# Two GpSimd instructions per norm root, one expert layer issued earlier, routing pieces a step later

## The chip, the cores and the metric

The kernel runs on one core of one Trainium2 chip. The metric is device time in microseconds (us). The engines are TensorE (PE: matrix products; PEld is its weight load), VectorE (DVE), ScalarE (ACT), GpSimd (POOL) and SyncE (SP, which here only issues DMAs). The engines run side by side, each through its own list of instructions in order, and wait for each other by semaphores.

## The reference

Two layers over x of 2 x 1024 x 128, fp32, a layer norm (no gain, no bias) after every residual:

```
x = layernorm(x + attention(x))          # 16 heads of 64, softmax
x = layernorm(x + channel_mix(x))        # sigmoid(r) * (relu(k)^2 @ W_v), token shift
x = layernorm(x + sign_attention(x))     # 16 heads of 8, causal sigmoid
x = layernorm(x + experts(x))            # 8 experts, top 1, capacity 256 a expert

def _layernorm(x, axis=-1, eps=1e-05):
    m = jnp.mean(x, axis=axis, keepdims=True)
    v = jnp.var(x, axis=axis, keepdims=True)
    return (x - m) / jnp.sqrt(v + eps)
```

The experts compute h = relu(x_e W1 + b1) and h W2 + b2; a router chooses one expert a token and weighs its row by the gate, and a token beyond an expert's capacity gets nothing.

## The kernel before

The program has four stages: the softmax attention; a **mixing stage** (output projection, first norm, channel mix, second norm); the sigmoid attention; and the **expert stage** with the third norm's last half and the fourth norm. The 2048 tokens are handled in the last three stages as four groups (`GROUPS`) of 4 blocks (`GB`) of 128 tokens. All order is written out by hand: each engine's block lists calls, and calls are issued in that order.

**The norm.** For a group, VectorE takes mean and variance of its 4 blocks (`norm_statistics`, L449 and L452), GpSimd makes 1/sqrt(variance + eps) of a 128x4 tile (`norm_root`, L465 to L475), and VectorE applies it (`norm_apply`, L483). In `norm_root` an addition and a power are followed by four small instructions, one Newton step; each waits for the semaphore of the one before, and only the last tells VectorE. There are 16 roots: norms 1 and 2 in the mixing stage (8 roots), norm 3 for groups 0 and 1 in the sigmoid attention and for groups 2 and 3 in the expert stage, norm 4 in the expert stage. In the mixing stage VectorE's list interleaves the groups: `residual1(g)`, `apply1(g)`, `mix(g)`, `activate_key(g)`, `residual2(g)`, `apply2(g)`, `split_low(g)`; TensorE's list has projections (L741), transposes (L750, L774), and the channel mix's products (L756, L758, L766), which read what these calls write.

**The sigmoid attention** has 8 passes (s) of 9 tiles (t). TensorE issues the scores of a tile, and two tiles (`BEHIND`) later its weighted sum (`weigh`, L889), which needs ACT's sigmoid (L962) and, on diagonal tiles, VectorE's mask (L1084). After the last tile two weighted sums are left: tile 7 (`NT - 2`) and tile 8 (`NT - 1`). Pieces of the routing of groups 0 and 1 are spread over the last passes.

**The expert stage** has 32 steps: step = 8 g + x is expert x on group g. In a step TensorE issues the first layer of the next step (`hidden`, L1396 to L1400) and the second layer of this one (`output`, L1408); ACT applies relu (L1469); VectorE adds the weighted result to y (`combine`, four instructions at L1604). Between the steps lie the pieces for later groups, at a step that the lists name: `turn_x3` (L1340), `router` (L1349), `turn_logits` (L1355) on TensorE at steps `at`, `at+1`, `at+2`; `choose_logits`, `choose_expert` (L1510 to L1527) on VectorE at `at+3`; `exponentials` (L1439) on ACT and `scale` (L1533 to L1545), `accumulate` on VectorE at `at+4`; for group 2 `at` is 4, for group 3 it is 9. The next group's `places` and `turn_gx` (L1375) come at x = 2, `low_part` and `weigh` (L1577, L1567 to L1572) at x = 4, `turn_weight` (L1380) at x = 5 and `bias` (L1385), `begin` (L1592) at x = 7. The fourth norm of the group before is `statistics4` at x = 1 and `apply4` at x = 7; for the last group both follow step 31.

In the expert stage the call `hidden(0)` stands first in `tensor_program`, after both left-over weighted sums; then come `bias(0)` and a wait until VectorE has read the attention's accumulator (`acc_read[1]`, L1103), and `hidden(1)`.

Of the kernel before, what the change touches and what calls it, by code (L numbers as in the profile page):

```python
# [13 lines left out]
P = 128  # L14
# [419 lines left out]
def norm_buffers(sb, sem, name):  # L434
# [4 lines left out]
            "square": [sb(f"{name}_square{n}", [P, GB]) for n in range(2)],  # L439
            "inverse": [sb(f"{name}_inverse{n}", [P, GB]) for n in range(2)],  # L440
            "stats_ready": sem(f"{name}_stats_ready"), "variance_ready": sem(f"{name}_variance_ready"),
            "root_steps": sem(f"{name}_root_steps"), "inverse_ready": sem(f"{name}_inverse_ready")}
# [12 lines left out]
ROOT_STEPS = 5  # L455


def norm_root(nc, pool, norm, g, minus_half):

    shifted, square, inverse = norm["shifted"][g % 2], norm["square"][g % 2], norm["inverse"][g % 2]
    done, before = norm["root_steps"], g * ROOT_STEPS
# [55 lines left out]
def mix_and_sigmoid_attention(nc, psum, x_rows, wo, w_o_loaded, w_rkv, columns, sign_v, choices, z_t, y3, acc_read, x3_ready, norm3, minus_half, experts, last_part_in):  # L519
# [6 lines left out]
    with ExitStack() as ctx:  # L526
# [207 lines left out]
        def _(pe):  # L734
# [174 lines left out]
            for t in range(NT - BEHIND, NT):  # L909
                weigh(QUADS - 1, t)  # L910
# [303 lines left out]
def mixture_of_experts(nc, psum, experts, z_t, y3, acc_read, x3_ready, norm3, minus_half, out, spare, ctx):  # L1214
# [171 lines left out]

    def tensor_program(pe):
        def hidden(step):

            g, x = step // E1, step % E1  # L1390
            if x == 0:
                pe.wait_ge(gxt_high, g + 1)
            if step >= 2:
                pe.wait_ge(hid_ready, step - 1)
            at, w = hidden_bank[step % 2], slice(x * P, (x + 1) * P)
            pe.matmul(at, w1_hi[:, w], gxt_hi[g % 2][:, :], start=True, stop=False)  # L1396
            pe.matmul(at, w1_lo[:, w], gxt_hi[g % 2][:, :], start=False, stop=False)
            if x == 0:
                pe.wait_ge(gxt_ready, g + 1)
# [15 lines left out]
        for step in range(GROUPS * E1):  # L1415
            g, x = step // E1, step % E1
            if step + 1 < GROUPS * E1:
                hidden(step + 1)
# [316 lines left out]
```

## Time and profile before

| | |
|---|---|
| median of 3 runs | 654.36 us (652.73 to 655.0) |
| profiled execution | 653.15 us |
| its span, first to last instruction | 651.1 us |
| mean granted TensorE clock | 0.964 of full speed |
| busy share of the span | PE 90%, DVE 67%, ACT 69%, POOL 21% |

The profile is one execution. The time of the profiled execution is 2.05 us longer than its span. The shares are means over stages with different limits; the mixing stage lies between 365.78 and 424.88 us, the sigmoid attention from there to 568.95, the expert stage behind it.

### The profile page before, as it was taken

Reading aid. Unit: us, or ns where it says so; the run is one execution under the profiler, and the core shown is the slowest. Engines: PE = TensorE matmul, PEld = TensorE weight load, DVE = VectorE, ACT = ScalarE, POOL = GpSimd, SP = SyncE. Lnnn points to the kernel's source line nnn. Section 1 sums busy time; section 2 is a strip of 40 time slices with the busy share of each in tenths; the row PEclk is TensorE's granted clock in tenths of the full one; section 3 lists DMA queues with packets and bytes.
Section 4 is the critical chain, followed back from the end, with each engine's and each line's share of the span. In section 5 each row is a group of like instructions: output and inputs, shape, how many; then the busy total and the mean of one; then the engine's idle time right before and its main releaser. Section 6 shows DMA issues by size and latency. Waiting matters only on the chain. (4 is left out here: it accounts for less than half of the span.)

```text
span 651.1 us, 12171 instructions
## 1 busy us (share of the span) xinstructions
PE 583.4 (90%) x4427; PEld 350.8 (54%) x4427; DVE 434.0 (67%) x1238; ACT 447.4 (69%) x797; POOL 136.4 (21%) x366
## 2 busy tenths in 40 slices
PE   5799999999999999999988786479999999888893
PEld 4565565655565566655545785333333333367773
DVE  3677766677766776677744286645565667696986
ACT  4677878788787877878855032269999999923331
POOL 0011111110111111111112142202343453330112
PEclk9899999999999999999989998669999999998998
DMA  5000000000000000000001202000000000000000
GB/s 197 1 2 1 0 2 2 2 2 1 1 2 1 1 1 1 2 2 1 2 2 68 91 1 68 0 2 1 1 2 2 1 1 2 3 1 1 17 18 32
DMA packets 4442, 8.66 MB, mean 13 GB/s; under 512 B 896, under 2 KB 2976, under 8 KB 4128
## 3 DMA queue, kind: packets, MB, share of 16 engines
q1 hardware_dynamic: 4384, 7.90, 3.5%
q8 instruction: 35, 0.57, 0.3%
q14 instruction: 23, 0.19, 0.1%
HBM read 6.85 MB, written 1.05 MB: 12 GB/s over the span
## 5 line engine op out<-in xcount | busy, mean ns | idle before, releaser
L298 ACT ACTIVATE a_e<-a_e,a_min 128x1024 f32<-128x1024 f32 (+7 forms) x256 | 195.4, 765 | 37.8 <-DVE a_min L356 37.0
L356 DVE CUSTOM_DVE_ANT_0 a_e<-psum,a_masks 128x1024 f32<-128x1024 f32 (+7 forms) x256 | 179.9, 754 | 40.9 <-PE psum L209 40.9
L224 PE MATMUL psum<-a_e,a_vs 128*64 128x512 f32 (+3 forms) x768 | 142.7, 499 | 5.0 <-POOL a_vs L421 4.2
L962 ACT ACTIVATE z_t<-psum 128x1024 f32<-128x1024 f32 x144 | 135.6, 1043 | 9.2 <-PE psum L831 8.2
L421 POOL TENSOR_TENSOR a_vs<-a_v,a_rec 128x128 f32<-128x128 f32 x128 | 52.1, 407 | 299.4 <-DVE a_rec L364 209.1
L224 PEld LDWEIGHTS psum<-a_e,a_vs 128*64 128x64 f32 x768 | 47.4, 136 | 80.5 <-issue 43.0
L889 PE MATMUL psum<-z_t,m_v 128*32 128x512 f32 (+3 forms) x832 | 78.2, 476 | 1.8 <-DVE z_t L1084 1.4
L209 PE MATMUL psum<-a_qh,a_kh 64*128 64x384 f32 (+3 forms) x384 | 74.3, 382 | 4.2 <-DVE a_min L356 4.2
L209 PE MATMUL psum<-a_qh,a_kl 64*128 64x384 f32 (+3 forms) x384 | 67.0, 342 | 0.0
L209 PE MATMUL psum<-a_ql,a_kh 64*128 64x384 f32 (+3 forms) x384 | 66.8, 342 | 0.0
L672 POOL COPY m_work<-m_work 32x64 f32<-32x64 f32 x120 | 41.0, 342 | 94.7 <-DVE m_work L1103 79.4
L209 PEld LDWEIGHTS psum<-a_qh,a_kh 64*128 64x128 f32 x384 | 36.7, 186 | 41.3 <-DVE a_min L356 23.6
L1084 DVE TENSOR_TENSOR z_t<-z_t,e_consts 128x512 f32<-128x512 f32 (+1 forms) x48 | 41.5, 865 | 24.2 <-ACT z_t L962 24.1
L364 DVE RECIPROCAL a_rec<-a_sum 128x2 f32<-128x2 f32 x128 | 21.0, 164 | 50.1 <-ACT a_e L298 50.1
L298 ACT ACTIVATION_READ_ACCUMULATOR a_e<-a_e,a_min 128x1 f32 x256 | 48.0, 187 | 0.0
L831 PE MATMUL psum<-m_q,m_k 32*128 32x512 f32 (+3 forms) x416 | 37.8, 403 | 10.5 <-ACT z_t L962 10.2
L831 PEld LDWEIGHTS psum<-m_q,m_k 32*128 32x128 f32 x416 | 18.7, 185 | 46.6 <-ACT z_t L962 20.9
L1604 DVE SCALAR_TENSOR_TENSOR z_t<-psum,e_weight,z_t 128x128 f32<-128x128 f32 x128 | 35.8, 342 | 9.2 <-PE psum L1408 8.8
L1469 ACT ACTIVATE z_t<-psum,e_b 128x512 f32<-128x512 f32 x32 | 21.7, 685 | 26.2 <-PE psum L1400 25.9
L209 PEld LDWEIGHTS psum<-a_qh,a_kl 64*128 64x128 f32 x384 | 36.9, 187 | 2.6
L209 PEld LDWEIGHTS psum<-a_ql,a_kh 64*128 64x128 f32 x384 | 37.1, 188 | 1.3
L1408 PEld LDWEIGHTS psum<-z_t 128*128 128x128 f32 x256 | 33.9, 196 | 6.3 <-ACT z_t L1469 2.1
(173 smaller groups left out, 823.6 us busy)
## 6 DMA issues: line engine op xcount, KB each, us to landing
z_t<-in_x_t SPq DMA_DIRECT2D x2, 512.0 KB, 4.8
m_work<-in_x_rows SPq DMA_DIRECT2D x1, 1024.0 KB, 4.7
m_choice<-in_choices SPq DMA_DIRECT2D x1, 1024.0 KB, 6.8
z_t<-in_w SPq DMA_DIRECT2D x2, 512.0 KB
out<-z_t SPq DMA_DIRECT2D x4, 256.0 KB, 2.1
z_t<-in_w_kq SPq DMA_DIRECT2D x1, 896.0 KB, 8.2
z_t<-in_w_v SPq DMA_DIRECT2D x1, 512.0 KB, 5.3
wo<-in_w_o SPq DMA_DIRECT2D x1, 512.0 KB, 8.9
```

Of the source, the lines that this page charges most:

```text
L209: m = pe.matmul(out[h][:, cut], k_part[par][rows, keys], q_part[par][rows, q0:q0 + width], start=(k_part is k_hi and q_part is q_hi), stop ...
L224: m = pe.matmul(z_acc[h * DH0:(h + 1) * DH0, c0:c1], v_scaled[i][:, h, :], e[h][i][:, c0:c1], start=(PLACE[i] == 0), stop=True, skip_group ...
L298: nc.scalar.activation(e[h][i][:, :], e[h][i][:, :], ACT.Exp, bias=row_min[:, h, i:i + 1], scale=-1.0, accum_out=row_sum[:, h, i:i + 1]).t ...
L356: nc.vector.tensor_tensor_reduce(e[h][i][:, :], scored(s, what, i, h), masks[:, T - w:T], 1.0, LARGEST, ALU.add, ALU.min, row_min[:, h, i: ...
L421: nc.gpsimd.tensor_tensor(v_scaled[i][:, :, :], v_all[:, at:at + P].rearrange("p (h d) -> p h d", h=2), row_rec[:, i, :].unsqueeze(2).broa ...
L672: engine.tensor_copy(out_rows[32 * c:32 * c + 32, :, j, :], squares[s % 2][32 * j:32 * j + 32, :].rearrange("p (n c d) -> p n c d", n=NB, ...
L831: m = pe.matmul(slot_of(s, t, j // 2)[:, j % 2, col:col + width], k_stack[s % 2][r, i * P:(i + 1) * P], q_stack[s % 2][r, q0:q0 + width], ...
L889: m = pe.matmul(acc[32 * j:32 * j + 32, q0:q0 + width], values[s % 2][:, i, j, :], a[n % RING1][:, j, col:col + width], start=((i, q0, wid ...
L962: nc.scalar.activation(a[n % RING1][:, 2 * pair:2 * pair + 2, 0:width_of(t)], slot_of(s, t, pair), ACT.Sigmoid, scale=4.0 * DH1 ** -0.5).t ...
L1084: nc.vector.tensor_tensor(diagonals, diagonals, from_key_on.unsqueeze(1).unsqueeze(1).broadcast_to([P, QUAD, count, P]), ALU.mult).then_in ...
L1408: m = pe.matmul(output_bank[step % 2][:, j * P:(j + 1) * P], hid[step % 2][:, j * P:(j + 1) * P], w2s[:, step % E1, :], start=True, stop=True)
L1604: m = nc.vector.scalar_tensor_tensor(y[:, n, :], output_bank[step % 2][:, j * P:(j + 1) * P], weight[g][:, j * E1 + x:j * E1 + x + 1], y[: ...
```

## The change

Three edits. `norm_root` keeps the addition and the power, and the power now signals VectorE; the four instructions of the Newton step, their tile and their semaphore are gone. `hidden` becomes a function that the attention's block can call, and `hidden(0)` is issued between the two left-over weighted sums. In the expert stage the pieces of groups 2 and 3 start at steps 5 and 10, `turn_weight` and its copy move from x = 5 to x = 6, and `apply4` moves from x = 7 to x = 4.

```diff
-    nc.gpsimd.tensor_scalar(shifted[:, :], norm["moments"][g % 2][:, :, 1], EPS, None, ALU.add).then_inc(done, 1)
-    pool.wait_ge(done, before + 1)
-    nc.gpsimd.tensor_tensor(inverse[:, :], shifted[:, :], minus_half, ALU.pow).then_inc(done, 1)
-    pool.wait_ge(done, before + 2)
-    nc.gpsimd.tensor_tensor(square[:, :], inverse[:, :], inverse[:, :], ALU.mult).then_inc(done, 1)
-    pool.wait_ge(done, before + 3)
-    nc.gpsimd.tensor_tensor(square[:, :], square[:, :], shifted[:, :], ALU.mult).then_inc(done, 1)
-    pool.wait_ge(done, before + 4)
-    nc.gpsimd.tensor_scalar(square[:, :], square[:, :], -0.5, 1.5, ALU.mult, ALU.add).then_inc(done, 1)
-    pool.wait_ge(done, before + 5)
-    nc.gpsimd.tensor_tensor(inverse[:, :], inverse[:, :], square[:, :], ALU.mult).then_inc(norm["inverse_ready"], 1)
+    nc.gpsimd.tensor_scalar(shifted[:, :], norm["moments"][g % 2][:, :, 1], EPS, None, ALU.add).then_inc(norm["shifted_ready"], 1)
+    pool.wait_ge(norm["shifted_ready"], g + 1)
+    nc.gpsimd.tensor_tensor(inverse[:, :], shifted[:, :], minus_half, ALU.pow).then_inc(norm["inverse_ready"], 1)
...
-            for t in range(NT - BEHIND, NT):
-                weigh(QUADS - 1, t)
+            weigh(QUADS - 1, NT - 2)
+            last_part["hidden"](pe, 0)
+            weigh(QUADS - 1, NT - 1)
             last_part["tensor"](pe)
...
-        hidden(0)
         bias(pe, 0)
         pe.wait_ge(acc_read[1], QUADS)
...
-            if x == 5 and g + 1 < GROUPS:
+            if x == 6 and g + 1 < GROUPS:
                 turn_weight(pe, g + 1)
...
-            for n, at in ((2, 4), (3, 9)):
+            for n, at in ((2, 5), (3, 10)):
...
-            if x == 7 and g >= 1:
+            if x == 4 and g >= 1:
                 apply4(g - 1)
```

The line `for n, at` is changed alike in the lists of TensorE, ACT and VectorE.

On TensorE at the end of the sigmoid attention the rows before are these (L889 the weighted sums, L1396 to L1400 a first expert layer, L1385 the bias product, L1408 a second layer):

```order
L889 MATMUL psum<-z_t,m_v 32x512 x8
L889 MATMUL psum<-z_t,m_v 32x128 x4
L889 MATMUL psum<-z_t,m_v 32x384 x4
L1396 MATMUL psum<-e_gxt_hi,e_w_hi 128x512
L1397 MATMUL psum<-e_gxt_hi,e_w_lo 128x512
L1400 MATMUL psum<-e_gxt_lo,e_w_hi 128x512
L1385 MATMUL psum<-e_b,e_weightt 128x512
```

The same place of the changed kernel, whose line numbers are smaller by 15 (L874 is L889, L1381 is L1396, L1371 is L1385):

```order
L874 MATMUL psum<-z_t,m_v 32x512 x8
L1381 MATMUL psum<-e_gxt_hi,e_w_hi 128x512
L1382 MATMUL psum<-e_gxt_hi,e_w_lo 128x512
L1385 MATMUL psum<-e_gxt_lo,e_w_hi 128x512
L874 MATMUL psum<-z_t,m_v 32x128 x4
L874 MATMUL psum<-z_t,m_v 32x384 x4
L1371 MATMUL psum<-e_b,e_weightt 128x512
```

The three products of the first layer have moved ahead of the eight of tile 8's weighted sum; what follows is as it was.

On VectorE, steps 7 to 9 of the expert stage before (L1527 ends `choose_expert(2)`, L1604 x4 is a `combine`, L1533 to L1545 `scale(2)`, L1554 and L1561 `accumulate(2)`, L449 `statistics4(0)`):

```order
L1527 TENSOR_TENSOR e_chosen<-e_tied,e_top 128x32
L1604 SCALAR_TENSOR_TENSOR z_t<-psum,e_weight,z_t 128x128 x4
L1533 TENSOR_SCALAR e_rest<-e_ex 128x32
L1535 RECIPROCAL e_rest<-e_rest 128x32
L1537 TENSOR_TENSOR e_ex<-e_ex,e_rest 128x32
L1539 TENSOR_REDUCE e_gate<-e_ex 128x4
L1541 RECIPROCAL e_gate<-e_gate 128x4
L1545 TENSOR_TENSOR m_work<-z_t,e_gate 128x512
L1554 TENSOR_REDUCE e_group_sum<-e_chosen 128x8
L1561 TENSOR_TENSOR e_earlier<-e_earlier,e_group_sum 128x8
L1604 SCALAR_TENSOR_TENSOR z_t<-psum,e_weight,z_t 128x128 x4
L449 BN_STATS e_norm_stats<-z_t 128x6 x4
```

And steps 8 and 9 of the changed kernel (L1512 ends `choose_expert(2)`, L1589 is the `combine`, L448 and L451 `statistics4(0)`, L1518 to L1530 `scale(2)`):

```order
L1512 TENSOR_TENSOR e_chosen<-e_tied,e_top 128x32
L1589 SCALAR_TENSOR_TENSOR z_t<-psum,e_weight,z_t 128x128 x4
L448 BN_STATS e_norm_stats<-z_t 128x6 x4
L451 BN_AGGR e_norm_moments<-e_norm_stats 128x2 x4
L1518 TENSOR_SCALAR e_rest<-e_ex 128x32
L1520 RECIPROCAL e_rest<-e_rest 128x32
L1522 TENSOR_TENSOR e_ex<-e_ex,e_rest 128x32
L1524 TENSOR_REDUCE e_gate<-e_ex 128x4
L1526 RECIPROCAL e_gate<-e_gate 128x4
L1530 TENSOR_TENSOR m_work<-z_t,e_gate 128x512
L1539 TENSOR_REDUCE e_group_sum<-e_chosen 128x8
L1546 TENSOR_TENSOR e_earlier<-e_earlier,e_group_sum 128x8
```

Both pieces come a step later, and `scale(2)`, which ended two steps ahead of `turn_gx(2)` at step 10 (x = 2 of group 1), now stands behind the statistics in step 9, right ahead of it.

## Rows read from the trace of the kernel before

**Rows 1.** The page: busy time, share of the span, instructions of each engine.
```profile
PE 583.4 (90%) x4427; PEld 350.8 (54%) x4427; DVE 434.0 (67%) x1238; ACT 447.4 (69%) x797; POOL 136.4 (21%) x366
```

**Rows 2.** Timeline, POOL, last root: start, us, instruction, [idle before <-releaser].
```profile
644.96 0.23 POOL L465 TENSOR_SCALAR e_norm_shifted<-e_norm_moments 128x4 f32<-128x4 f32 x1 [7.68 <-DVE e_norm_moments L452]
645.27 1.04 POOL L467 TENSOR_TENSOR e_norm_inverse<-e_norm_shifted,minus_half 128x4 f32<-128x4 f32 x1
...
647.23 0.20 POOL L475 TENSOR_TENSOR e_norm_inverse<-e_norm_inverse,e_norm_square 128x4 f32<-128x4 f32 x1
```

**Rows 3.** Timeline, DVE, five applies of the mixing stage that wait for POOL.
```profile
370.48 1.23 DVE L483 TENSOR_SCALAR m_work<-m_work,m_norm_moments,m_norm_inverse 128x128 f32<-128x128 f32 x4 [2.68 <-POOL m_norm_inverse L475]
...
401.74 1.11 DVE L483 TENSOR_SCALAR m_x<-m_work,m_norm_moments,m_norm_inverse 128x128 f32<-128x128 f32 x4 [0.69 <-POOL m_norm_inverse L475]
...
404.39 1.12 DVE L483 TENSOR_SCALAR m_work<-m_work,m_norm_moments,m_norm_inverse 128x128 f32<-128x128 f32 x4 [0.93 <-POOL m_norm_inverse L475]
...
414.74 1.11 DVE L483 TENSOR_SCALAR m_x<-m_work,m_norm_moments,m_norm_inverse 128x128 f32<-128x128 f32 x4 [1.75 <-POOL m_norm_inverse L475]
...
421.09 1.11 DVE L483 TENSOR_SCALAR m_x<-m_work,m_norm_moments,m_norm_inverse 128x128 f32<-128x128 f32 x4 [2.59 <-POOL m_norm_inverse L475]
```

**Rows 4.** Timeline, PE, the mixing stage's first transposes.
```profile
371.76 1.11 PE L750 MATMUL psum<-e_consts,m_work 128*128 128x128 f32 x4 [3.45 <-DVE m_work L483]
```

**Rows 5.** Timeline, POOL, a small root instruction beside a busy DVE.
```profile
379.78 0.63 POOL L473 TENSOR_SCALAR m_norm_square<-m_norm_square 128x4 f32<-128x4 f32 x1
```

**Rows 6.** Timeline, PE, the end of the sigmoid attention.
```profile
570.36 1.07 PE L889 MATMUL psum<-z_t,m_v 128*32 128x128 f32 x16 [1.41 <-DVE z_t L1084]
571.36 0.50 PE L1396 MATMUL psum<-e_gxt_hi,e_w_hi 128*128 128x512 f32 x1
```

**Rows 7.** Timeline, DVE, the same place.
```profile
571.99 0.71 DVE L1103 STREAM_TRANSPOSE m_work<-psum 128x512 f32<-128x512 f32 x1
573.23 0.69 DVE L1592 TENSOR_TENSOR z_t<-psum,z_t 128x512 f32<-128x512 f32 x1 [0.53 <-PE psum L1385]
```

**Rows 8.** Timeline, PE, the expert stage: two waits, group 2's transposes, two late steps.
```profile
584.42 0.66 PE L1340 MATMUL psum<-e_consts,z_t 128*128 128x128 f32 x4 [2.00 <-DVE z_t L483]
...
588.79 0.43 PE L1349 MATMUL psum<-m_work,e_wr 128*32 128x128 f32 x8 [0.85 <-ACT m_work L1445]
...
600.72 0.64 PE L1375 MATMUL psum<-e_consts,m_work 128*128 128x128 f32 x4
...
635.24 0.48 PE L1396 MATMUL psum<-e_gxt_hi,e_w_hi 128*128 128x512 f32 x1
...
636.83 0.48 PE L1396 MATMUL psum<-e_gxt_hi,e_w_hi 128*128 128x512 f32 x1
```

**Rows 9.** Timeline, DVE: group 2's choice, its gate, its scaled rows, the next statistics.
```profile
596.05 0.18 DVE L1510 TENSOR_TENSOR e_logits<-psum,e_br 128x32 f32<-128x32 f32 x1
...
598.42 0.17 DVE L1533 TENSOR_SCALAR e_rest<-e_ex 128x32 f32<-128x32 f32 x1
...
599.67 0.69 DVE L1545 TENSOR_TENSOR m_work<-z_t,e_gate 128x512 f32<-128x512 f32 x1
...
601.63 0.86 DVE L449 BATCH_NORM_STATS2 e_norm_stats<-z_t 128x6 f32<-128x128 f32 x4
```

**Rows 10.** Busy time by stretch: us, PE, PEld, DVE, ACT, POOL (x), PEclk, DMA.
```profile
371.62:375.04 3.42, 3.28 (x16) 3.28 (x17) 0.77 (x3) 1.93 (x3) 0.00 (x0) 0.50 0.00 0
...
590.08:593.49 3.41, 3.41 (x16) 3.12 (x15) 1.13 (x4) 0.91 (x2) 0.00 (x0) 0.50 0.00 0
```

**Rows 11.** Timeline, DVE, the tail: last combines, two applies of the fourth norm.
```profile
640.37 2.29 DVE L1604 SCALAR_TENSOR_TENSOR z_t<-psum,e_weight,z_t 128x128 f32<-128x128 f32 x8 [0.47 <-PE psum L1408]
642.57 1.11 DVE L483 TENSOR_SCALAR z_t<-z_t,e_norm_moments,e_norm_inverse 128x128 f32<-128x128 f32 x4
643.59 0.87 DVE L449 BATCH_NORM_STATS2 e_norm_stats<-z_t 128x6 f32<-128x128 f32 x4
...
647.46 1.11 DVE L483 TENSOR_SCALAR z_t<-z_t,e_norm_moments,e_norm_inverse 128x128 f32<-128x128 f32 x4 [2.59 <-POOL e_norm_inverse L475]
```

More of the change, by code:

```diff
@@ L438, in norm_buffers @@
             "shifted": [sb(f"{name}_shifted{n}", [P, GB]) for n in range(2)],
-            "square": [sb(f"{name}_square{n}", [P, GB]) for n in range(2)],
             "inverse": [sb(f"{name}_inverse{n}", [P, GB]) for n in range(2)],
             "stats_ready": sem(f"{name}_stats_ready"), "variance_ready": sem(f"{name}_variance_ready"),
-            "root_steps": sem(f"{name}_root_steps"), "inverse_ready": sem(f"{name}_inverse_ready")}
+            "shifted_ready": sem(f"{name}_shifted_ready"), "inverse_ready": sem(f"{name}_inverse_ready")}
 def norm_statistics(nc, dve, norm, g, y):
@@ L452, in norm_statistics @@
         nc.vector.bn_aggr(moments[:, j, :], stats[:, j, :]).then_inc(norm["variance_ready"], 1)
[L455 removed]
 def norm_root(nc, pool, norm, g, minus_half):
[L462 to L463 removed]
+    shifted, inverse = norm["shifted"][g % 2], norm["inverse"][g % 2]
     pool.wait_ge(norm["variance_ready"], (g + 1) * GB)
[L465 to L475 removed]
+    nc.gpsimd.tensor_scalar(shifted[:, :], norm["moments"][g % 2][:, :, 1], EPS, None, ALU.add).then_inc(norm["shifted_ready"], 1)
+    pool.wait_ge(norm["shifted_ready"], g + 1)
+    nc.gpsimd.tensor_tensor(inverse[:, :], shifted[:, :], minus_half, ALU.pow).then_inc(norm["inverse_ready"], 1)
 def norm_apply(nc, dve, norm, g, y, out, ready):
@@ L1385, in bias, with hidden @@
         pe.matmul(turned_bank[g % 2], weight_t[g % 2][:, :], b2s[:, :], start=True, stop=True).then_inc(bias_psum, 1)
-    def tensor_program(pe):
[L1388 to L1399, printed above, removed]
-            pe.matmul(at, w1_hi[:, w], gxt_lo[g % 2][:, :], start=False, stop=True).then_inc(hid_psum, 1)
+    def hidden(pe, step):
+        g, x = step // E1, step % E1
+        if x == 0:
+            pe.wait_ge(gxt_high, g + 1)
+        if step >= 2:
+            pe.wait_ge(hid_ready, step - 1)
+        at, w = hidden_bank[step % 2], slice(x * P, (x + 1) * P)
+        pe.matmul(at, w1_hi[:, w], gxt_hi[g % 2][:, :], start=True, stop=False)
+        pe.matmul(at, w1_lo[:, w], gxt_hi[g % 2][:, :], start=False, stop=False)
+        if x == 0:
+            pe.wait_ge(gxt_ready, g + 1)
+        pe.matmul(at, w1_hi[:, w], gxt_lo[g % 2][:, :], start=False, stop=True).then_inc(hid_psum, 1)
+    def tensor_program(pe):
         def output(step):
@@ L1417, in tensor_program @@
             if step + 1 < GROUPS * E1:
-                hidden(step + 1)
+                hidden(pe, step + 1)
             output(step)
@@ L1472, in scalar_program @@
                 high_part(g + 1)
-            if x == 5 and g + 1 < GROUPS:
+            if x == 6 and g + 1 < GROUPS:
                 turned_weight(g + 1)
-            for n, at in ((2, 4), (3, 9)):
+            for n, at in ((2, 5), (3, 10)):
                 if step == at + 1:
@@ L1640, in vector_program @@
                 begin(g + 1)
-            for n, at in ((2, 4), (3, 9)):
+            for n, at in ((2, 5), (3, 10)):
                 if step == at + 3:
@@ L1653, in mixture_of_experts @@
             "vector": vector_program, "setup_done": setup_done, "roots": gpsimd_roots,
-            "turn_x3": turn_x3, "router": router, "turn_logits": turn_logits, "places": places, "turn_gx": turn_gx,
+            "hidden": hidden, "turn_x3": turn_x3, "router": router, "turn_logits": turn_logits, "places": places, "turn_gx": turn_gx,
             "turn_weight": turn_weight, "exponentials": exponentials, "copied_x3": copied_x3, "copied_logits": copied_logits,
```

## The prediction

> **What bounds the kernel now.** I read first the page's busy shares: TensorE is busy for 90% of the span and GpSimd for 21% [rows 1]. Read alone, that says a change on GpSimd is worth nothing. So I went on by stage, and looked in each for what ends the waits of the engine that sets the end. In the sigmoid attention ACT's sigmoids follow one another almost without idle time, the two roots made there end well before their use, and I cost this stage at nothing. In the mixing stage TensorE waits for VectorE, and VectorE for GpSimd: five applies name the root's last instruction as what ended their idle time, 2.68, 0.69, 0.93, 1.75 and 2.59 us [rows 3]. In the expert stage TensorE goes at 1.59 us a step when nothing holds it (635.24 to 636.83) and is held at two places in the first steps: 2.00 us for group 2's transposes, which need VectorE's apply, and 0.85 us for the router [rows 8]. After the last step there is a chain with no cover: combine, the apply of group 2, statistics, root, apply of group 3, with 2.59 us of waiting for the root [rows 11].
>
> **The root.** The addition starts at 644.96, the power runs from 645.27 to 646.31, and the Newton step's last instruction ends at 647.43 [rows 2]. VectorE is released by the power now, so a root on the path is shorter by 647.43 - 646.31 = 1.12 us. No instruction is added and none of the two that stay changes its operands, so the price is their old duration. There are 16 roots; what counts is whose end VectorE waits for, and each wait can shrink by 1.12 at most, or by its whole length if that is less.
>
> In the mixing stage: the first wait (2.68) gives 1.12; behind it TensorE works through projections that do not get shorter, partly at 1.2 GHz, so I take 1.0 of it. The second apply of norm 1 waits for no root that counts, since VectorE is busy with other work until the root is there. The waits of 0.69 and 0.93 go wholly; the second of these roots also starts earlier, because GpSimd is done earlier with the one ahead of it. The waits of 1.75 and 2.59 give 1.12 each. That makes 1.0 + 0.69 + 0.93 + 1.12 + 1.12 = 4.9 us [rows 3]. One more wait of this kind lies where TensorE is still busy with projections, and I count nothing for it. Behind each of these applies VectorE or TensorE's transposes go on at once, and the next apply's variance is computed from them, so the gains add up. At the least only the first and the last two count (3.2), less some 0.8 if TensorE runs more of the stage at 1.2 GHz: 2.4. At the most the shorter first idle time (3.45, now 2.3) leaves the clock up, and the transposes lose half of their 1.11 and the projections behind them as much: 6.0 [rows 4].
>
> In the tail the root is 1.12 shorter, and the apply of group 2, which took 642.57 to 643.59, that is 1.02, leaves for step 28, where VectorE has room. I take off 0.1 for VectorE coming later out of its steps: 2.0 us [rows 11].
>
> **The first expert layer.** TensorE is idle for 1.41 us before tile 8's weighted sum; the first layer, half of a step and so about 0.8 us, fits in [rows 6, 8]. Its data is there long before, and the bank that it writes is free by then. So the bias product starts 0.8 earlier, and VectorE's add of it, which waited 0.53 for TensorE, starts 0.5 earlier [rows 7]. TensorE itself gains almost nothing: the next layer needs the accumulator read, which VectorE does from 571.99 to 572.70 whatever TensorE did. I carry 0.5 us, on VectorE's side, into the next steps.
>
> **The pieces a step later.** The wait of 2.00 us goes, since a step later the apply that it waited for is done. What follows is not gone but moved: the weight's transposes and the router still wait for VectorE and ACT, in step 6 now. TensorE leaves that place 0.5 us sooner than before and with one step more done, so it is ahead by 1.59 + 0.5 = 2.1 us.
>
> This lead is lost at step 10. There `turn_gx(2)` needs group 2's scaled rows. Before, choice and scaling took VectorE from 596.05 to 599.67 + 0.69 = 600.36, one combine among them, and TensorE came at 600.72, just behind [rows 8, 9]. In the changed order choice stands in step 8, and in step 9 the statistics of group 0 (0.86 and the aggregates, 1.2 in all [rows 9]) stand ahead of the scaling. From the end of output 8 VectorE needs a combine of 1.15 (half of 2.29 [rows 11]), then 4.31 as before, and 1.2: 6.7 us. TensorE needs two steps, 3.2 us, and perhaps 0.3 of waiting for a relu that stands behind the gate's exponentials on ACT. So it waits some 3.2 us, and behind it are queued group 3's transposes and the next layers, and so ACT's relu and VectorE's combines. Lead less wait is -1.1. Later, the weight's transposes of groups 2 and 3, at x = 6, find their data ready: two waits like the one of 0.85 go, +1.7. Against that VectorE's step 12 carries the apply of group 0 too (1.02) and the choice of group 3 comes behind it, with ACT's exponentials and the relus behind those: I put 1.4 on it. The sum of the middle is -1.1 + 1.7 - 1.4 = -0.8 us. At the best the step 10 wait is short and the lead is kept: +1.5. At the worst the waits are followed by low clock, -3.5.
>
> On that clock: from 371.62, after an idle time of 3.45, the granted clock was 0.50, that is 1.2 GHz, and the transposes took 1.11; from 590.08 it was 0.50 again for 3.41 us, in which TensorE was busy throughout, behind waits of 2.00 and 0.85 [rows 4, 8, 10]. At half speed such a stretch costs at most 1.7 us. Before has one such stretch in the expert stage; I expect one, and perhaps a second behind step 10, and hold the sum.
>
> The Trainium skill ("TensorE: Matmul & The Clock Gate", HAM oscillation) says that idle gaps between bursts make the gate throttle, so that the first matmuls after a gap run cold. The rows at 371.62 agree with it. By that rule the wait of step 10 would always bring one more low stretch: 1.7 us more than the sum.
>
> **Sum.** 4.9 + 2.0 - 0.8 = 6.1 us. The profiled execution took 653.15, its span 651.1 and 2.05 around it, which stays. 653.15 - 6.1 = 647.05. The median of the runs is 654.36, 1.2 above the profiled execution, so for a median I forecast 648.3.
>
> **Rivals.** (a) The mixing stage gives 2.4 only, because TensorE's products at 1.2 GHz take the place of the shorter roots. For it: granted clock of 0.50 in that stage; against it: the two longest waits have nothing but VectorE and GpSimd in them. 654.36 - 2.4 - 2.0 + 0.8 = 650.8. (b) The expert stage keeps its lead, because VectorE gets to the scaling in time: +1.5 in place of -0.8, 646.0. For it: the time of 600.72 before was hardly a wait; against it: the statistics in step 9. (c) The two instructions that stay get longer. One root instruction took 0.63 beside a busy VectorE, where its like takes 0.20 [rows 2, 5]. If both of each of the five roots grew by 0.43, that is 4.3 us: 652.6, no change that can be told. Against it: in the waits of rows 3 VectorE is idle. The Trainium skill ("GPSIMD Engine Reference", Specifications) has such a rule, that GpSimd shares its SBUF interfaces with VectorE and contends with it; row 5 agrees. (d) Little gain in both stages: (a) with the middle's worst, 654.36 - 2.4 - 2.0 + 3.5 = 653.5. (e) Slower: from the wait of step 10 on, TensorE stays at 1.2 GHz, since each step now waits for VectorE. A step takes up to 1.59 us more. The gain of 6.1 is used up after 4 such steps; with six of the 21 steps left it costs 9.5, and the time is 657.8. For it: the low stretch at 590.08 behind waits of this sort. Against it: the clock came back after 3.41 us and stayed up for the rest of the steps.
>
> **How the numbers follow.** The forecast has 0.58, with 647.0 to 650.0 as its own range; (a) 0.14, (b) 0.16, (c) 0.03, (d) 0.05, (e) 0.04. Up to 0.3%, 2.0 us, is what a measurement of this kernel cannot tell from no change. Faster by more are the forecast, (a) and (b), 0.88; within it (c) and (d), 0.08; slower (e), 0.04. The range goes from 645.4, somewhat under (b) for the mixing stage's upper bound, to 651.8, a little over (a).
>
> **What would show it.** In the new profile: two GpSimd rows a root and none at the old four lines; the mixing stage shorter by some 4.9, with the waits for the root at its last two applies near 0.6 and 1.5, and those of 0.69 and 0.93 gone; the first layer ahead of tile 8's sum, in an idle time that was there; no 2.00 us wait at group 2's transposes, and a wait of about 3 us at `turn_gx(2)` in step 10; behind the last combine only statistics, a root of 1.35 and one apply. The forecast is wrong if the mixing stage gives under 3, if the wait at step 10 is under 1 or over 5, or if the low clock fills more than two stretches of the expert stage.

## The result, and the profile after

The changed kernel takes 645.41 us (median of 4 runs, 644.77 to 649.50) against 654.68 us for the kernel before (4 runs); the ratio is 0.9878, 95% interval [0.9834, 0.9923]. A second measurement (the first experiment below) gives 0.9893 [0.9850, 0.9936]. The forecast was 648.3, in a range from 645.4 to 651.8.

The profiled execution of after was the longest of its four, 649.50 us with a span of 647.7, so its span alone says little. I read it by stages, between instructions that every trace has: the first residual of the mixing stage (VectorE), the first projection of the sigmoid attention (TensorE, `psum<-m_xt_hi,m_choose`), the start of tile 7's weighted sum in the last pass (TensorE, x16; 566.73 in before, where 568.95 above is that sum's end), the first VectorE instruction behind the last combine on which the end depends, and the end of the span.

| trace (us) | start of mixing | mixing | sigmoid attention | expert stage | tail |
|---|---|---|---|---|---|
| before | 365.78 | 59.10 | 141.85 | 75.84 | 8.5 |
| after | 367.70 | 53.80 | 142.58 | 77.24 | 6.4 |
| after, second trace | 365.91 | 52.21 | 141.87 | 76.40 | 6.4 |

The profiled execution comes to the mixing stage 1.92 us later than before, in code that the change does not touch. From there on it gains 5.3 in the mixing stage and 2.1 in the tail, and loses 0.7 and 1.4 between them: 5.3 us, of which the span shows 3.4.

The page of after, busy time of each engine; it answers to [rows 1]:

```profile
PE 584.6 (90%) x4427; PEld 350.4 (54%) x4427; DVE 433.7 (67%) x1238; ACT 447.6 (69%) x797; POOL 122.8 (19%) x302
```

GpSimd has 64 instructions fewer, 4 for each root, and 13.6 us less of busy time; the other engines have as many as before. The last root in the timeline of after, beside [rows 2]:

```profile
642.69 0.23 POOL L458 TENSOR_SCALAR e_norm_shifted<-e_norm_moments 128x4 f32<-128x4 f32 x1 [8.12 <-DVE e_norm_moments L451]
643.00 1.04 POOL L460 TENSOR_TENSOR e_norm_inverse<-e_norm_shifted,minus_half 128x4 f32<-128x4 f32 x1
```

Addition and power take as long as they did, and nothing follows them. The applies of the mixing stage in after, timeline of VectorE; the first row and the last four answer to [rows 3]:

```profile
371.28 1.25 DVE L468 TENSOR_SCALAR m_work<-m_work,m_norm_moments,m_norm_inverse 128x128 f32<-128x128 f32 x4 [1.57 <-POOL m_norm_inverse L460]
381.83 1.11 DVE L468 TENSOR_SCALAR m_work<-m_work,m_norm_moments,m_norm_inverse 128x128 f32<-128x128 f32 x4
389.33 1.08 DVE L468 TENSOR_SCALAR m_x<-m_work,m_norm_moments,m_norm_inverse 128x128 f32<-128x128 f32 x4
390.93 1.11 DVE L468 TENSOR_SCALAR m_work<-m_work,m_norm_moments,m_norm_inverse 128x128 f32<-128x128 f32 x4
401.68 1.09 DVE L468 TENSOR_SCALAR m_x<-m_work,m_norm_moments,m_norm_inverse 128x128 f32<-128x128 f32 x4
403.28 1.11 DVE L468 TENSOR_SCALAR m_work<-m_work,m_norm_moments,m_norm_inverse 128x128 f32<-128x128 f32 x4
412.48 1.12 DVE L468 TENSOR_SCALAR m_x<-m_work,m_norm_moments,m_norm_inverse 128x128 f32<-128x128 f32 x4 [0.90 <-POOL m_norm_inverse L460]
417.71 1.12 DVE L468 TENSOR_SCALAR m_x<-m_work,m_norm_moments,m_norm_inverse 128x128 f32<-128x128 f32 x4 [1.47 <-POOL m_norm_inverse L460]
```

The second to fourth apply of before, which the prediction left out:

```profile
381.11 1.11 DVE L483 TENSOR_SCALAR m_work<-m_work,m_norm_moments,m_norm_inverse 128x128 f32<-128x128 f32 x4
388.61 1.08 DVE L483 TENSOR_SCALAR m_x<-m_work,m_norm_moments,m_norm_inverse 128x128 f32<-128x128 f32 x4
391.29 1.11 DVE L483 TENSOR_SCALAR m_work<-m_work,m_norm_moments,m_norm_inverse 128x128 f32<-128x128 f32 x4 [0.99 <-POOL m_norm_inverse L475]
```

Measure each apply from the stage's start, in before (365.78) and in after (367.70). The way to the first is 1.12 shorter, from the third to the fourth 1.08, from the fifth to the sixth 1.05, to the seventh 1.15, to the eighth 1.12; from the fourth to the fifth it is 0.30 longer (10.45, then 10.75), and the other two differ by 0.08 or less. The sum is 5.3.

These ways end at an apply, and an apply can come earlier while nothing behind it does. The fourth is of that kind. Here are TensorE's transposes of what it wrote, and the addition of the root that the fifth apply needs (timelines of TensorE and GpSimd; two rows of before, then two of after):

```profile
393.07 0.60 PE L750 MATMUL psum<-e_consts,m_work 128*128 128x128 f32 x4
399.24 0.23 POOL L465 TENSOR_SCALAR m_norm_shifted<-m_norm_moments 128x4 f32<-128x4 f32 x1 [7.99 <-DVE m_norm_moments L452]
...
393.78 0.60 PE L735 MATMUL psum<-e_consts,m_work 128*128 128x128 f32 x4
399.95 0.23 POOL L458 TENSOR_SCALAR m_norm_shifted<-m_norm_moments 128x4 f32<-128x4 f32 x1 [9.11 <-DVE m_norm_moments L451]
```

From the stage's start both come 1.21 us earlier in after, which is the 1.12 of the first apply and 0.09 on the way behind it. The 1.08 of the fourth apply is not in it: TensorE, busy with products, takes up its result 1.78 us behind its start in before and 2.85 in after. From the root's addition to the fifth apply it takes 2.50 in before and 1.73 in after, so the wait of 0.69 [rows 3] is gone with 0.77 us. By what each gave the stage, the 5.3 is 1.21, 0.77, 1.05, 1.15 and 1.12.

TensorE, and one VectorE row, in after, timeline: the first transposes of the mixing stage, the end of the attention, the bias add, and the expert stage. They answer to [rows 4], [rows 6 to 8]:

```profile
372.58 0.66 PE L735 MATMUL psum<-e_consts,m_work 128*128 128x128 f32 x4 [2.28 <-DVE m_work L468]
...
566.23 0.50 PE L1381 MATMUL psum<-e_gxt_hi,e_w_hi 128*128 128x512 f32 x1
...
567.71 1.07 PE L874 MATMUL psum<-z_t,m_v 128*32 128x128 f32 x16 [0.52 <-DVE z_t L1070]
...
569.98 0.65 DVE L1577 TENSOR_TENSOR z_t<-psum,z_t 128x512 f32<-128x512 f32 x1
...
581.37 0.62 PE L1326 MATMUL psum<-e_consts,z_t 128*128 128x128 f32 x4
584.54 0.31 PE L1366 MATMUL psum<-e_consts,e_weight 128*96 128x128 f32 x1 [0.96 <-DVE e_weight L1557]
585.71 0.42 PE L1335 MATMUL psum<-m_work,e_wr 128*32 128x128 f32 x8 [0.85 <-ACT m_work L1430]
...
597.18 1.12 PE L1361 MATMUL psum<-e_consts,m_work 128*128 128x128 f32 x4 [2.73 <-DVE m_work L1530]
...
610.34 1.16 PE L1394 MATMUL psum<-z_t 128*128 128x128 f32 x8 [1.80 <-ACT z_t L1454]
```

The first layer stands in TensorE's idle time ahead of tile 8's sum, which was 1.41 us and is 0.52 now [rows 6]. Group 2's transposes (581.37) no longer wait; they waited 2.00 us [rows 8]. At step 10 TensorE waits 2.73 for the scaled rows. The wait of 1.80 is new: the second layer of step 15 waits for a relu that stands behind group 3's exponentials on ScalarE. The granted clock in after, busy time by stretch (us, PE, PEld, DVE, ACT, POOL, then PEclk), beside [rows 10]:

```profile
373.81:377.22 3.41, 3.41 (x18) 3.41 (x18) 2.47 (x6) 1.45 (x3) 0.00 (x0) 0.50 0.00 0
595.68:602.50 6.82, 5.32 (x27) 4.58 (x27) 2.89 (x12) 1.88 (x3) 1.04 (x1) 0.50 0.01 2
```

One stretch at 1.2 GHz in the expert stage, as before, but around the wait of step 10 and 6.82 us long. The tail of after, timeline of VectorE, beside [rows 11]:

```profile
640.15 1.13 DVE L1589 SCALAR_TENSOR_TENSOR z_t<-psum,e_weight,z_t 128x128 f32<-128x128 f32 x4 [0.22 <-PE psum L1394]
641.32 0.87 DVE L448 BATCH_NORM_STATS2 e_norm_stats<-z_t 128x6 f32<-128x128 f32 x4
642.22 0.38 DVE L451 BATCH_NORM_AGGREGATE e_norm_moments<-e_norm_stats 128x2 f32<-128x6 f32 x4
644.08 1.12 DVE L468 TENSOR_SCALAR z_t<-z_t,e_norm_moments,e_norm_inverse 128x128 f32<-128x128 f32 x4 [1.47 <-POOL e_norm_inverse L460]
```

The apply of group 2 is gone from it (1.02), and the wait for the root is 1.12 shorter.

### The profile page after: what moved, and what is told of

It is laid out like the page before. It is cut to its first block and busy times, and to the rows that moved or that the text cites. A ratio compares the mean times of both kernels' runs of the same rounds, so it can differ in the third digit from the quotient of the medians.

```text
span 647.7 us, 12107 instructions
## 1 busy us (share of the span) xinstructions
PE 584.6 (90%) x4427; PEld 350.4 (54%) x4427; DVE 433.7 (67%) x1238; ACT 447.6 (69%) x797; POOL 122.8 (19%) x302
## 3 DMA queue, kind: packets, MB, share of 16 engines
HBM read 6.85 MB, written 1.05 MB: 12 GB/s over the span
## 5 line engine op out<-in xcount | busy, mean ns | idle before, releaser
L421 POOL TENSOR_TENSOR a_vs<-a_v,a_rec 128x128 f32<-128x128 f32 x128 | 52.1, 407 | 301.4 <-DVE a_rec L364 211.2
L874 PE MATMUL psum<-z_t,m_v 128*32 128x512 f32 (+3 forms) x832 | 78.9, 480 | 1.0 <-DVE z_t L1070 0.5
L1589 DVE SCALAR_TENSOR_TENSOR z_t<-psum,e_weight,z_t 128x128 f32<-128x128 f32 x128 | 35.9, 343 | 10.0 <-PE psum L1394 9.7
L1394 PE MATMUL psum<-z_t 128*128 128x128 f32 x256 | 35.2, 282 | 3.6 <-ACT z_t L1454 2.2
```

Of the source, the lines that this page charges most:

```text
L421: nc.gpsimd.tensor_tensor(v_scaled[i][:, :, :], v_all[:, at:at + P].rearrange("p (h d) -> p h d", h=2), row_rec[:, i, :].unsqueeze(2).broa ...
L874: m = pe.matmul(acc[32 * j:32 * j + 32, q0:q0 + width], values[s % 2][:, i, j, :], a[n % RING1][:, j, col:col + width], start=((i, q0, wid ...
L1394: m = pe.matmul(output_bank[step % 2][:, j * P:(j + 1) * P], hid[step % 2][:, j * P:(j + 1) * P], w2s[:, step % E1, :], start=True, stop=True)
L1589: m = nc.vector.scalar_tensor_tensor(y[:, n, :], output_bank[step % 2][:, j * P:(j + 1) * P], weight[g][:, j * E1 + x:j * E1 + x + 1], y[: ...
```

## The experiments

Theory S says that the gain is the sum of the prediction's stages, some 6 us, and that what the first medians show beyond it is clock. Theory C says that the change is worth more, and that the profiled execution was held by low clock behind step 10. Later runs bring rivals of their own. A low stretch is one in which the granted clock is 0.50, that is 1.2 GHz. The stage times of all traces (us), with the ratio of the time to that of before and the number of low stretches in the expert stage:

| run | ratio | mixing | expert stage | tail | low stretches |
|---|---|---|---|---|---|
| `again` | 0.9893 | 52.21 | 76.40 | 6.4 | 1 |
| `roots_only` | 0.9898 | 52.07 | 75.81 | 7.4 | 1 |
| `steps_only` | 1.0001 | 59.17 | 76.40 | 7.5 | 1 |
| `choice_early` | 0.9813 | 52.65 | 71.63 | 6.4 | 0 |
| `hidden_back` | 0.9847 | 54.30 | 75.05 | 6.4 | 2 |
| `gates_late` | 0.9804 | 53.81 | 71.62 | 6.4 | 0 |
| `slow_first` | 0.9840 | 55.28 | 71.65 | 6.4 | 0 |
| `apply_only` | 0.9897 | 53.83 | 76.76 | 6.4 | 2 |
| `choice_again` | 0.9811 | 53.11 | 71.63 | 6.4 | 0 |
| `hidden_again` | 0.9856 | 54.31 | 75.03 | 6.4 | 2 |
| `apply_late0` | 0.9789 | 52.84 | 72.42 | 6.4 | 1 |
| `before_again` | one time | 60.08 | 75.89 | 8.5 | 1 |

**`again`: the changed kernel once more.** No edit.

> The changed kernel itself, for a second trace and a paired ratio. Theory S (the sum): the changed kernel's true gain is the sum of the stages in its profile, mixing stage -5.3, tail -2.0, expert steps +1.3, so about 6 us, and the 9 us between the medians has 3 us of clock luck in it: expect a ratio near 0.990 (648 against 654.5). Theory C (the clock): the profiled execution was an unlucky one, with TensorE at 1.2 GHz for 6.8 us behind the wait of step 10; where that stretch is 3.4 us or absent the expert steps cost nothing extra: expect a ratio near 0.986 (645.5) and, if the new profile is of that sort, a span near 643.5 with less low clock behind step 10.

Measured: 0.9893 [0.9850, 0.9936], 647.20 against 653.69 us, so 6.5 us. The ratio is near the 0.990 of theory S, but its interval holds the 0.986 of theory C too. The second trace has 52.21, 76.40 and 6.4, and the step-10 wait is 2.73 again. Its low stretch behind step 10 is 3.41 us long in place of 6.82, and its span is 642.8, as C had it; its expert stage is 0.84 us shorter.

**`roots_only`: the first edit alone.**

```diff
-    nc.gpsimd.tensor_tensor(inverse[:, :], shifted[:, :], minus_half, ALU.pow).then_inc(done, 1)
...
-    nc.gpsimd.tensor_tensor(inverse[:, :], inverse[:, :], square[:, :], ALU.mult).then_inc(norm["inverse_ready"], 1)
+    nc.gpsimd.tensor_tensor(inverse[:, :], shifted[:, :], minus_half, ALU.pow).then_inc(norm["inverse_ready"], 1)
```

> The kernel before with the first edit alone (two instructions a root). Theory S: mixing stage -5.3 and tail -1.1, expert steps unchanged: 6.4 us under before, 648. Theory C: the same, give or take 1.5 us of low clock. A rival (the mixing stage's shorter roots are hidden by TensorE) would give only the tail and the first and last waits, under 3 us.

Measured: 0.9898 [0.9867, 0.9928], 646.98 us; the whole change cannot be told from it. Mixing stage 52.07, tail 1.1 shorter, expert stage as before. Timeline of TensorE in it (group 2's transposes, then the weights' transposes of groups 2 and 3):

```profile
577.50 0.66 PE L1325 MATMUL psum<-e_consts,z_t 128*128 128x128 f32 x4 [2.01 <-DVE z_t L468]
...
600.70 0.31 PE L1365 MATMUL psum<-e_consts,e_weight 128*96 128x128 f32 x1 [0.83 <-DVE e_weight L1557]
...
617.34 0.31 PE L1365 MATMUL psum<-e_consts,e_weight 128*96 128x128 f32 x1 [0.86 <-DVE e_weight L1557]
```

These three waits are what the order of before costs.

**`steps_only`: the other two edits alone**, with the Newton step.

```diff
-            for t in range(NT - BEHIND, NT):
-                weigh(QUADS - 1, t)
+            weigh(QUADS - 1, NT - 2)
+            last_part["hidden"](pe, 0)
+            weigh(QUADS - 1, NT - 1)
...
-            if x == 5 and g + 1 < GROUPS:
+            if x == 6 and g + 1 < GROUPS:
                 turn_weight(pe, g + 1)
...
-            for n, at in ((2, 4), (3, 9)):
+            for n, at in ((2, 5), (3, 10)):
...
-            if x == 7 and g >= 1:
+            if x == 4 and g >= 1:
                 apply4(g - 1)
```

> The changed kernel with the four Newton instructions put back, so the edits on the first expert layer, the routing steps and the apply alone. Theory S: the apply out of the tail gives 1.0, the expert steps lose 1.3 (a wait of about 2.7 us at the transposes of group 2's scaled rows): 654.5 to 655, no change. Theory C: between -2 and +1.5, by how much low clock follows the wait. A rival (the moved steps are what brought the 3 us that the sum lacks) expects 651 or less.

Measured: 1.0001 [0.9977, 1.0024]. The mixing stage is 59.17, the tail 1.0 shorter, the expert stage 0.6 longer. Its step 10 and 15, timeline of TensorE:

```profile
601.49 0.66 PE L1376 MATMUL psum<-e_consts,m_work 128*128 128x128 f32 x4 [2.73 <-DVE m_work L1545]
...
613.80 1.16 PE L1409 MATMUL psum<-z_t 128*128 128x128 f32 x8 [1.78 <-ACT z_t L1469]
```

So these waits come from the order and not from the roots. The three waits of `roots_only`, 3.70 us together, have gone, and these two, 4.51 together, have come.

**`choice_early`: group 2's choice in step 7, its exponentials and scaling in step 8.**

```diff
-                if step == at + 3:
+                if step == at + (2 if n == 2 else 3):
...
-                if step == at + 4:
+                if step == at + (3 if n == 2 else 4):
```

> The changed kernel with group 2's choice at step 7 and its gate's exponentials and scaling at step 8, a step earlier than in the change, while its transposes and router stay at the change's steps. Both theories expect the wait of 2.73 us at the transposes of group 2's scaled rows to go, since the scaled rows are then there some 3 us earlier, and TensorE's stretch at 1.2 GHz behind it too. If the wait alone matters: 2 us under the changed kernel. If the low clock comes with the wait: 3 to 4 us under the profiled execution of the change. If VectorE is what sets the pace there, no change.

Measured: 0.9813 [0.9777, 0.9849], 640.27 us. Step 10 and step 15 on TensorE, timeline, and the granted clock of nearly the whole stage, by stretch:

```profile
590.31 0.66 PE L1361 MATMUL psum<-e_consts,m_work 128*128 128x128 f32 x4
...
601.02 1.16 PE L1394 MATMUL psum<-z_t 128*128 128x128 f32 x8 [1.79 <-ACT z_t L1454]
```

```profile
565.00:630.00 65.00, 59.78 (x412) 50.18 (x409) 59.30 (x239) 25.20 (x43) 8.18 (x18) 1.00 0.04 13
```

The step-10 wait is gone, and no stretch at 1.2 GHz is left. The expert stage is 4.77 us shorter than in `again`. Of that 3.14 are waits (2.73, and 0.41 at the second layer of the same step); 1.63 remain for the low stretch. So what C looked for, time held back by the wait of step 10 and the clock behind it, is there, but in every trace of this order and not in one unlucky execution. The medians of `choice_early` and `again` differ by 6.9 us, more than the 4.8 of the stage; the rest lies outside it.

**`hidden_back`: as `choice_early`, the first layer behind tile 8's sum again.**

```diff
-            last_part["hidden"](pe, 0)
             weigh(QUADS - 1, NT - 1)
+            last_part["hidden"](pe, 0)
             last_part["tensor"](pe)
```

> The variant with group 2's choice a step earlier, but the first expert layer issued behind tile 8's weighted sum again, as before the change. Theory S (the early layer fills idle time of TensorE and nothing waits for it): the stretch from the start of tile 7's sum to group 2's transposes stays at 17.3 us, and the time equals that of the variant (0.9813 of the kernel before) within 0.3%. Rival E (the early layer carries 0.5 us into the steps, as the prediction had it): that stretch grows to 17.8 us and the ratio to 0.982, with VectorE's add of the bias product 0.5 us later and its delay still there at the first combines.

Measured: 0.9847 [0.9818, 0.9876]. From tile 7's sum to group 2's transposes it takes 17.72 us (562.35 to 580.07) against 17.28 in `choice_early`: the early layer is worth 0.44 us there, as rival E has it. But the stage is 3.4 longer. The other 3 us are two stretches at 1.2 GHz:

```profile
585.58:589.00 3.42, 3.42 (x12) 2.27 (x11) 1.13 (x4) 0.69 (x1) 0.00 (x0) 0.50 0.00 0
606.06:609.48 3.42, 3.42 (x9) 2.16 (x9) 3.09 (x10) 0.57 (x1) 0.00 (x0) 0.50 0.00 0
```

**`gates_late`: as `choice_early`, group 3's exponentials and scaling in step 15.**

```diff
-                if step == at + (3 if n == 2 else 4):
+                if step == at + (3 if n == 2 else 5):
```

> The variant with group 2's choice a step earlier, and in addition group 3's exponentials and scaling one step later, in step 15 in place of 14. Theory S (each wait of TensorE in the expert stage is paid in full, because nothing later waits longer): the wait of 1.79 us at the second layer of step 15, behind a relu that stands behind the exponentials on ScalarE, goes; the expert stage is 1.8 us shorter and the ratio 0.9785. Rival M (the wait moves on): the second layer of step 16 waits in its place, or group 3's transposes in step 18, and the ratio stays at 0.981.

Measured: 0.9804 [0.9774, 0.9835], expert stage 71.62 against 71.63. Timeline of TensorE:

```profile
603.10 1.13 PE L1394 MATMUL psum<-z_t 128*128 128x128 f32 x8 [0.50 <-DVE z_t L1589]
...
610.12 1.13 PE L1394 MATMUL psum<-z_t 128*128 128x128 f32 x8 [1.15 <-DVE z_t L1589]
```

Rival M is right in that the wait moves on: 1.79 us in step 15 behind ScalarE's relu became 0.50 in step 15 and 1.15 in step 18, both behind VectorE's combines.

**`slow_first`: as `choice_early`, the Newton step back in the first of 16 roots.**

```diff
-            norm_root(nc, pool, norm1, 0, minus_half)
+            norm_root(nc, pool, norm1, 0, minus_half, newton=True)
```

> The variant with group 2's choice a step earlier, with the Newton step put back at one root of sixteen: the first one, norm 1 of group 0. Theory K (a longer idle time of TensorE in front of the first transposes is what brings the clock down behind it): the first apply comes 1.1 us later, a stretch at 1.2 GHz follows at the projections, the time from the first apply to the second is 10.6 us in place of 8.9, and the whole costs 2.8 us, a ratio of 0.9855. Rival L (where the stretches at 1.2 GHz fall is chance): 1.1 us in all, 8.9 us between these applies, ratio 0.983.

Measured: 0.9840 [0.9801, 0.9880]. From the stage's start the first apply comes at 4.70 us (371.91 less 367.21), as in before. From it to the second apply it takes 10.48 us, which is K's number. But in `gates_late`, with the short root, it takes 10.56 as well, behind a like stretch. So this run does not separate K from L; the runs below do more.

**`apply_only`: as `roots_only`, with the fourth norm's apply at x = 4.**

```diff
-            if x == 7 and g >= 1:
+            if x == 4 and g >= 1:
                 apply4(g - 1)
```

> The kernel before with the short roots (0.9898 alone) and of the other edits only the apply of the fourth norm at x = 4 in place of x = 7; pieces of groups 2 and 3 and the first layer stay where they were. Theory S (the middle costs nothing, since VectorE has room in the steps): tail 6.4 us in place of 7.39, ratio 0.988. Rival W (the apply of group 0 now stands ahead of group 3's choice in step 12, ScalarE's exponentials and the relu behind them come later, and TensorE waits for that relu some 1 to 2.8 us in step 14): ratio 0.990 to 0.992, no better than the short roots alone.

Measured: 0.9897 [0.9864, 0.9929]. The interval holds S's 0.988 too, but the trace is as rival W has it: beside `roots_only` the tail is 1.0 shorter and the expert stage 0.95 longer, with a wait in step 14 (timeline of TensorE):

```profile
606.02 2.07 PE L1393 MATMUL psum<-z_t 128*128 128x128 f32 x8 [1.39 <-ACT z_t L1454]
```

**`choice_again`, `hidden_again`, `apply_late0`**: `choice_early` and `hidden_back` once more, on one chip, and beside them `choice_early` with the apply of group 0 in step 19 in place of 12.

```diff
-            if x == 4 and g >= 1:
+            if x == 4 and g >= 2:
                 apply4(g - 1)
+            if step == 19:
+                apply4(0)
```

> The variant with group 2's choice a step earlier, unchanged, as the partner of the two runs beside it. Both theories: ratio 0.981, no wait over 0.5 us at step 10, expert stage 71.6 us; if a stretch at 1.2 GHz falls into the expert stage this time, 73.3.

> The same variant with the first expert layer behind tile 8's weighted sum, unchanged from its first run, on the same chip as its partner. Theory E (the early layer carries 0.4 to 0.5 us into the steps, and the rest of the difference seen was where the low clock fell): 0.4 us longer to group 2's transposes, ratio 0.0007 above its partner. Rival G (the waits of 0.4 us at the first steps, which the early layer removes, also bring stretches at 1.2 GHz into the expert stage): two such stretches again, and a ratio 0.003 to 0.006 above its partner.

> The variant with group 2's choice a step earlier, with the fourth norm's apply of group 0 taken out of step 12 and put into step 19. Theory S (VectorE's work ahead of group 3's choice sets the wait of 1.79 us in step 15, and less of it is a shorter wait): that wait is 0.8 us, the expert stage 70.6 us in place of 71.6, ratio 0.0016 below the variant's. Rival M (the wait moves on, as it did when the exponentials were put a step later): some wait of 1 us appears at group 3's transposes in step 18 or behind step 19, and the stage stays at 71.6.

Measured: 0.9811 [0.9778, 0.9844], 0.9856 [0.9830, 0.9882] and 0.9789 [0.9763, 0.9814]. The two orders of the first layer differ by 0.0045, with intervals that overlap a little; both traces with the late layer have two low stretches in the expert stage, and of the five with the early layer and group 2's choice early, four have none and one has one. That is what rival G expects. That the waits at the first steps bring the stretches is a reading of these counts and is not shown. `apply_late0` has the wait of step 15 at 0.76, and the one of step 23 has grown from 0.60 to 1.09 (timeline of TensorE):

```profile
601.07 1.16 PE L1394 MATMUL psum<-z_t 128*128 128x128 f32 x8 [0.76 <-ACT z_t L1454]
...
616.76 1.13 PE L1394 MATMUL psum<-z_t 128*128 128x128 f32 x8 [1.09 <-DVE z_t L1589]
```

So about half of the 1.03 moved on, as M has it, and half stayed, as S has it; a low stretch in the same trace hides it in the stage's 72.42. At 640.13 us it has the lowest median here, but its interval overlaps with that of `choice_again`, so it is not shown to be faster.

**`before_again`: the kernel before, a second trace.** No edit.

> The kernel before, once more, for a second trace of it. Theory K (the longer idle time of TensorE ahead of the first transposes, 3.45 us with the Newton step, brings the clock down behind it): a stretch at 1.2 GHz again at the first projections, and 10.6 us from the first apply to the second, as in all three traces with the Newton step in the first root so far. Rival L (chance: of ten traces with the short first root five have that stretch and five don't): no stretch there, and 8.8 to 9.4 us, with even odds.

Measured: no low stretch at the first projections, so theory K fails here. The second apply comes 9.93 us behind the first, less than K's 10.6 and more than L's 8.8 to 9.4, because it waits for the root there (timeline of VectorE):

```profile
378.95 1.12 DVE L483 TENSOR_SCALAR m_work<-m_work,m_norm_moments,m_norm_inverse 128x128 f32<-128x128 f32 x4 [0.94 <-POOL m_norm_inverse L475]
```

A low stretch comes at the next projections instead (by stretch), and the mixing stage is 60.08 us:

```profile
381.56:384.97 3.41, 3.41 (x18) 3.41 (x17) 2.42 (x10) 1.29 (x2) 2.02 (x2) 0.50 0.00 0
```

Of the thirteen other traces, the three with the Newton step in the first root (`before`, `steps_only`, `slow_first`) have the stretch at the first projections, and of the ten with all roots short five have it. These counts alone are no case for K or L. What parts the traces is how long TensorE is idle ahead of the first transposes. That is 2.14 to 3.48 us in the eight traces that have the stretch, whichever the root, and 0 to 1.56 in the six that don't. The first transposes of `before_again`, `again` and `choice_early`, three of these six, beside 3.45 in before and 2.28 in after (timeline of TensorE):

```profile
370.31 0.66 PE L750 MATMUL psum<-e_consts,m_work 128*128 128x128 f32 x4 [0.32 <-DVE m_work L483]
...
370.80 0.66 PE L735 MATMUL psum<-e_consts,m_work 128*128 128x128 f32 x4 [0.76 <-DVE m_work L468]
...
370.09 0.66 PE L735 MATMUL psum<-e_consts,m_work 128*128 128x128 f32 x4 [1.56 <-DVE m_work L468]
```

In five of the six, all but `choice_early`, a low stretch lies in the projections ahead of the first norm, which take 16.16 us in place of 14.53 and so leave less time to wait. So K's mechanism fits all fourteen traces, but the root's 1.12 us does not decide it. This too is a reading of counts: no run set the idle time alone.

The mixing stage with all roots short is 53.3 us on the mean (52.07 to 54.31), with all of them long 59.5 (59.10 to 60.08, three traces): no trace of the one kind comes near the other, and the difference is 6.2. Among the traces with the low stretch at the first projections it is 5.1 (54.0 on the mean of five, against 59.10 and 59.17).

## Why the prediction was right

**The root (4.9 in the mixing stage): right, wait by wait.** The first wait gave 1.21, with 0.09 of it behind the apply, where 1.0 was put. The wait of 0.69 gave 0.77 and that of 0.93 gave 1.05, so they went wholly and a little more; the last two gave 1.15 and 1.12, with 0.90 and 1.47 left of them. The wait of 0.99, counted at nothing because TensorE was busy there, gave nothing: the apply came 1.08 earlier and TensorE took up its result no sooner. The sum is 5.3 in the profiled execution, and 5.1 over the traces with the same low stretch. Over all traces the term is 6.2, a little over the upper bound of 6.0. What exceeds 5.3 is clock: where the stretch at the first projections is missing, the way to the second apply is 8.8 to 9.4 us in place of 10.6. The upper bound had put this on the shorter idle time of TensorE (3.45, now 2.3), and that step is wrong: at 2.14 to 2.39 us of idle time the stretch came in all five such traces. It is missing where a stretch fell into the projections ahead, in code that the change does not touch, and in `choice_early`, where the idle time was 1.56.

**The tail (2.0): right.** It gave 2.1, as 1.12 from the root (`roots_only`: 7.4) and 1.03 from the apply (`steps_only`: 7.5).

**The middle (0.8 lost): right on balance.** It lost 0.6 in `again` and 1.4 in the profiled execution with its longer low stretch. The parts: the wait of 2.00 is gone; the wait of step 10, put at 3.2, is 2.73 in all three traces with this order; the waits of the weights' transposes, put at 1.7 together, are 0.83 and 0.86 in `roots_only` and gone in `again`. The 1.4 put on group 0's apply ahead of group 3's choice is a wait of 1.8 for the relu. The 0.5 us carried from the early first layer is 0.44; that it also kept stretches at 1.2 GHz away, as the two pairs suggest, was not foreseen.

**The rivals.** (a) falls: the mixing stage gains at least 4.7 in every trace with all roots short. (b) falls: the lead is lost at step 10 as forecast; `choice_early` is what (b) would have been, and it gains more than (b) said, since clock goes with the wait. (c) falls: the contended root is one that nobody waits for. Timelines of VectorE and GpSimd in after:

```profile
385.51 1.38 DVE L987 SCALAR_TENSOR_TENSOR m_work<-m_x1t,m_cols,m_work 128x512 f32<-128x512 f32 x2
385.68 0.63 POOL L458 TENSOR_SCALAR m_norm_shifted<-m_norm_moments 128x4 f32<-128x4 f32 x1 [6.18 <-DVE m_norm_moments L451]
386.40 1.39 POOL L460 TENSOR_TENSOR m_norm_inverse<-m_norm_shifted,minus_half 128x4 f32<-128x4 f32 x1
```

The addition took 0.63 and the power 1.39, where those of the last root take 0.23 and 1.04; VectorE was busy during the whole of the addition and the first 0.49 us of the power. The Trainium skill ("GPSIMD Engine Reference", Specifications) has GpSimd share its SBUF interfaces with VectorE and contend with VectorE instructions that have two SBUF inputs; L987 has two, and these rows agree with it. (d) falls with (a). (e) falls: behind step 10 the clock stayed low for 6.82 us at most, and 3.41 in the second trace, where 1.2 GHz cost about 1.6 us (4.77 less 3.14), not the 9.5 of six steps.

On the clock behind step 10 the sum was held, with one stretch in the stage. Each of the three traces with the wait of 2.73 has one stretch at that place, and lacks the one that before has at 590.08. The Trainium skill ("TensorE: Matmul & The Clock Gate", HAM oscillation) has the first matmuls after an idle gap run cold; the stretches at that wait agree, three of three. But they came in place of the one of before and not beside it, so the 1.7 us that the prediction named for that rule is not in the time. Waits of 0.96 and 0.85 in the same traces had no stretch behind them.

**The whole.** The gain is 6.5 us by the second measurement and 9.3 by the medians of the first, whose runs were 4 a side; the sum said 6.1. That the first median, 645.41, still lies in the range, 0.01 us above its lower end, is luck: single runs of the changed kernel lie between 641.54 and 649.50. Of the four runs behind that median only the longest has a trace, so what made the others shorter is not shown. By `roots_only` the roots give all of the gain that can be measured. By the stages the tail gains 1.0 more from the moved apply, and the expert stage loses 0.6 to 1.4.

## What to carry to other kernels

Price a wait that gets shorter by following the work to its next use, and read the gain there too. The fourth apply came 1.08 us earlier and its next use no sooner; the fifth had the shorter wait and gave 0.77. Compared from apply to apply, the two look the other way round. Work that is put later to spare one wait can be too late for the next, so write down for each piece when its input is there and when its output is due: the two edits that move work gave nothing together that could be measured, and group 2's choice a step earlier gave 4.8 us, of which a third was clock. Where an engine has little slack over a stretch, moving its work inside that stretch moves most of the wait along.

## What was not expected of the hardware

With all roots short the mixing stage takes 52.1 to 54.3 us from one trace to the next, by where the stretches at 1.2 GHz fall: 53.8 to 54.3 with one behind the first apply, 52.1 to 53.1 without. Ahead of it, in code that no run changes, its start lies between 364.26 and 367.70 over the fourteen traces. So spans of single profiles, not read by stages, do not show a difference of 3 us. In the second trace of the changed kernel one stretch lies in the projections ahead of the first norm (by stretch):

```profile
354.46:357.87 3.41, 3.41 (x18) 3.41 (x18) 0.00 (x0) 0.00 (x0) 1.77 (x3) 0.50 0.81 298
```

These projections take 16.16 us there and 14.53 in before, and it costs nothing: the first residual starts at 365.91 in place of 365.78, and TensorE waits 0.76 for the first apply in place of 3.45 [rows 4]. Behind that apply a like stretch costs 1.2 to 1.8 us, and in the expert stage 1.5 to 1.6. So a low stretch costs by how far TensorE sets the time while it lasts.
